# Attention plan: the second pass of each turn placed from 0.85 to 1.82 turns instead of 1.0 to 1.97

### What does this kernel compute?

```python
h = _layernorm(x) * (1 + ca) + sa
q, k, v = (h @ Wq, h @ Wk, h @ Wv)            # 16, 4 and 4 heads of 64
q, k = _apply_rope(q, cos, sin), _apply_rope(k, cos, sin)
scores = einsum('bkgqd,bkpd->bkgqp', qg, k) * scale
scores = where(causal, scores, -1e30)
out = einsum('bkgqp,bkpd->bkgqd', softmax(scores), v)
x = x + ga * (out @ Wo)
...                                           # experts, selective scan, experts
```

### Which lines change?

Four constants of the plan move together: start and end of the second pass, and (`OUT`) the time of the output projection and of the re-read of the input. `LATE` is relative to `S2_END` and stays. The exponentials, GpSimd's sums and the normalisation are placed relative to these steps and move with them. First scores, rotations, values and the transposes of the maxima keep their places.

```diff
-S2_START, S2_END, LATE, OUT = 1.0, 1.97, 0.033, 2.05
+S2_START, S2_END, LATE, OUT = 0.85, 1.82, 0.033, 1.90
```

### Where does the old version spend its time?

The page is one execution under the profiler, slowest core; times in us unless marked ns, Lnnn a source line. Parts: engine busy times, 40 slices in busy tenths (PEclk is TensorE's granted clock), DMA queues, the critical chain, the costliest instruction groups (busy, mean ns, idle before and its releaser), DMA issues. The chain is left out here.

```text
span 1739.9 us, 26896 instructions
## 1 busy us (share of the span) xinstructions
PE 1486.6 (85%) x8683; PEld 992.4 (57%) x8683; DVE 1224.1 (70%) x2820; ACT 797.0 (46%) x1384; POOL 1175.2 (68%) x1037
## 2 busy tenths in 40 slices
PE   4799899999999999999999998989976646544994
PEld 3355556665555755655755656888853313313994
DVE  6976766666777576776576623666469998995774
ACT  2146445345444346444344443534466766532441
POOL 3277677667777677777577775454668565877774
PEclk7699999999999999999999999998988868675997
DMA  6253443333332311322222103023466554533336
GB/s 176 61 110 72 81 91 74 86 67 93 74 86 46 77 37 38 74 60 52 50 46 61 41 13 90 9 63 101 112 169 162 126 141 126 136 112 115 91 94 175
DMA packets 129233, 151.72 MB, mean 87 GB/s; under 512 B 15827, under 2 KB 88927, under 8 KB 128712
## 3 DMA queue, kind: packets, MB, share of 16 engines
q1 hardware_dynamic: 121928, 135.40, 32.9%
q0 software_dynamic: 7168, 14.62, 2.8%
HBM read 65.56 MB, written 34.21 MB: 57 GB/s over the span
## 5 line engine op out<-in xcount | busy, mean ns | idle before, releaser
L860 DVE CUSTOM_DVE_ANT_0 ring<-ring,mask 128x128 f32<-128x128 f32 (+7 forms) x512 | 384.7, 769 | 196.9 <-PE ring L714 131.1
L947 ACT ACTIVATE prob<-ring 128x512 f32<-128x512 f32 x576 | 317.4, 598 | 300.3 <-PE ring L731 299.0
L999 POOL TENSOR_TENSOR acc<-acc,prob 128x512 f32<-128x512 f32 x272 | 347.9, 1279 | 87.6 <-ACT prob L947 65.0
L747 PE MATMUL ps_o<-prob,v 128*64 128x256 f32 x2304 | 281.8, 386 | 1.1 <-issue 0.7
L730 PE MATMUL ring<-x,k 128*128 128x512 f32 x576 | 264.0, 458 | 5.4 <-ACT prob L947 5.4
L731 PE MATMUL ring<-x,k 128*128 128x512 f32 x576 | 227.0, 394 | 0.0
L996 POOL TENSOR_TENSOR acc<-prob 128x512 f32<-128x512 f32 x144 | 183.7, 1276 | 41.3 <-ACT prob L947 40.0
L747 PEld LDWEIGHTS ps_o<-prob,v 128*64 128x64 f32 x2304 | 154.3, 137 | 98.2 <-issue 30.9
L3039 POOL TENSOR_TENSOR hc<-st,m_crep 128x1024 f32<-128x1024 f32 x64 | 149.8, 2342 | 75.4 <-DVE st L2725 66.0
L968 POOL TENSOR_TENSOR other<-other,sin 128x512 f32<-128x512 f32 x96 | 122.5, 1276 | 88.5 <-DVE ring L833 88.4
L730 PEld LDWEIGHTS ring<-x,k 128*128 128x128 f32 x576 | 107.9, 187 | 90.2 <-issue 57.0
(11 more groups left out here) (425 smaller groups left out, 3057.6 us busy)
## 6 DMA issues: line engine op xcount, KB each, us to landing
x<-other SPq DMA_DIRECT2D x256, 128.0 KB, 2.3
x_rep<-u_mem SPq DMA_DIRECT2D x64, 512.0 KB, 4.7
x<-rot SPq DMA_DIRECT2D x128, 128.0 KB, 2.3
sorted_in<-zeros SPq DMA_DIRECT2D x3, 1548.0 KB, 11.7
e_sorted<-sorted_in SPq DMA_DIRECT2D x18, 258.0 KB, 3.5
sorted_out<-e_hid SPq DMA_DIRECT2D x18, 256.0 KB, 2.3
slots_in<-zeros SPq DMA_DIRECT2D x2, 2192.0 KB, 15.1
c_rows<-slots_in SPq DMA_DIRECT2D x16, 274.0 KB, 3.2
```

Of the source, the lines that this page charges most:

```text
L747: mm = e.matmul(ps_o[s * D:(s + 1) * D, qb % 2 * 2 * P:(qb % 2 + 1) * 2 * P], v[g % 2][:, kb, :], prob[i % NPROB][:, s * 2 * P:(s + 1) * 2 ...
L860: e.tensor_tensor_reduce(ps, ps, mask, 1.0, -3.0 * NEG, ALU.add, ALU.min, neg_m[g % 2][:, c, h, qb % QPC:qb % QPC + 1]).then_inc(s1_max.se ...
L947: e.activation(prob[i % NPROB][:, :], banks(("s2",) + key, BANK), ACT.Exp, scale=-1.0).then_inc(s2_exp.sem, 1)
L999: e.tensor_tensor(total[:, :], total[:, :], tile[:, :], ALU.add).then_inc(summed.sem, 1)
```

### How fast was the old version?

| | |
|---|---|
| time, median of 3 runs | 1740.18 us (1739.44 to 1740.85) |
| profiled execution: its own time, its span | 1741.59 us, 1739.9 us |
| PE busy in the span | 1486.6 us (85%) |
| DVE, ACT, POOL busy | 1224.1 (70%), 797.0 (46%), 1175.2 us (68%) |
| mean granted TensorE clock | 0.92 |
| 32 transposes of row maxima (L721), first and last start | 46.0 and 1020.1 us |
| PE waiting for DVE's row maxima (L713 behind L860) | 10.0 us in 10 waits |

### What happened to the run time?

The kernel now needs 2.8% more time.

The changed kernel takes 1787.68 us (median of 5 runs, 1786.21 to 1794.61) against 1740.18 us: ratio 1.0283, 95% interval 1.0268 to 1.0299, 47.5 us slower. The profiled execution is the slowest of the five, with a span of 1792.8 us against 1739.9 us, so the traces differ by 52.9 us.

The account below looks back on a forecast made before the run. TensorE was taken to bound the steady turns; 16 waits of 1.2 to 2 us, 19 to 32 us in all, less 6.4 us at the ends, were put at about +14 us: 1752 us predicted, between 1733 and 1770.

Parts of the forecast that it names:

- TensorE bounds the steady turns: In the steady turns TensorE was taken as the bound, 72.38 of 74 us busy at full clock.
- TensorE stands still about 1.3 us in each turn: Second scores from query block 4 on wait for their maxima in 16 turns; 1.2 to 2 us each, 19 to 32 us.
- a chain of 5.1 us: From the second maxima's transpose through ScalarE's copy and four transfers to the last row landing: 5.1 us, an estimate.
- a distance of 3.8 us: From that transpose to the first second score needing it: 0.061 turns or 3.8 us, previously 0.21 turns or 13 us.
- The change adds no work: Whole kernel: each group's second scores, value products and sums only move 0.15 turns earlier against its first scores.
- a distance that shrinks with the shift: Steady turns: second scores move closer behind the second maxima's transpose, 13 us to 3.8 us, so TensorE waits.
- The gain at the ends, 6.4 us: Head and tail: 0.15 turns at 60 and 45 us traded for a joint turn of 62.3 us, giving 6.4 us back.

### Why was the prediction wrong?

The forecast was +12 us (1752 us, from 1733 to 1770), and slower as the likeliest side. The side was right, and that was luck: the wait that was to carry it brought nothing measurable. The size was not right (47.5 us). In short: the loss lies in the 15 steady turns (939.4 us before, 990.9 after), and the main cause that the runs show is that the shift deals out anew which bank of PSUM each TensorE step writes. Those steps share a ring of six banks, and a step stands still until another engine has read what its bank held. With nothing but this assignment altered, the kernel before took 50 us more and the changed kernel 18 us less. A group's first scores find the maximum of each query row; its second scores, which run between the first scores of the next group, need those maxima.

**TensorE bounds the steady turns: held.** It was busy 96% of them before and 94% after, and the busy times of the other engines hardly moved (the longest, GpSimd's, 685 us in either kernel).

**"TensorE stands still about 1.3 us in each turn" for the second set of row maxima: the step that failed.** The 1.3 us were a chain of 5.1 us (transpose, ScalarE's copy, four transfers) less a distance of 3.8 us. The distance came out right: 4.0 us where nothing is waited for. The chain was too long: it is 4.3 us in a steady turn. The copy starts 0.32 us behind the transpose's start there, not 0.67 us as in the last turn, from which the chain was read. And the transfer was taken to land 2.3 us after the start of its issue, from the row of the 128 KB transfers, where those of the maxima have 2 KB: in the last turn the fourth was issued from 1081.15 to 1081.72 us and the score that needed it started at 1082.86, so at most 1.7 us from the start of the issue. Then what reached TensorE was 0.3 us in 12 turns, none in three and about 1.9 us in the last, some 5.4 us in all, where the forecast had 19 to 32 us. And with the wait taken away altogether (the first half's maxima sent into both halves of the operand) the kernel took 1788.4 us against 1787.7 us. The forecast's own sum was loose as well: 19 to 32 us less 6.4 is 13 to 26 us, and 1752 us lies just below its low end.

**"The change adds no work" and so the rest stays as it is: the step that was missing.** The plan's times do more than set distances. They set the one order in which TensorE merges two passes, and the kernel derives from them which PSUM bank each step writes: it takes the bank expected to be free earliest and waits, at run time, for the reader of what the bank held. Moving one pass against the other changes both. The forecast put this at nothing, and the 15 steady turns grew by 51.5 us. The bank's part is shown by the runs that changed nothing else: with one number of the allocation altered in the kernel before (a first score taken to hold its bank for 0.06 turns instead of 0.05), and with every engine's list of instructions the same, the kernel took 1789.8 us, 50 us more and as slow as the change. With three such numbers altered in the changed kernel, again in the same order, it took 1769.9 us, 18 us less, and its steady turns became 19.8 us shorter. So at least 19.8 of the 51.5 us are the banks; for the rest there are only the estimates below. TensorE's visible waits for ring banks in the steady turns were 33.6 us (before), 54.7 us (after), 40.6 us (after with the other allocation) and 69.7 us (before with the other allocation). A count in the plan points the same way, but is too coarse to rank kernels by: of the 256 first scores that need two banks, 1 lands on a bank of the ring user just before it in the kernel before, 29 in the changed one, 19 in the changed one with the better numbers, yet only 9 in the kernel before with the other allocation, the slowest of them.

**That the cost would come from a distance that shrinks with the shift: wrong.** With a shift of 0.01 turns, where the maxima still stand 0.20 turns ahead, the kernel took 1758.2 us, 18 us more. Of the kernel before, two neighbours were tried, this shift and the other allocation, and both were slower.

**The gain at the ends, 6.4 us, was mis-sized and partly of the wrong sign.** The attention's tail gave 4.0 us back, where 0.15 turns at 45 us are 6.7 us. The head, priced at almost nothing (0.15 turns at 60 us go, 0.15 turns at 62.3 us come), cost 6.3 us. It was read as a stage with room on TensorE, since VectorE was the busier one. But the clock granted there was 0.50 (1.2 GHz) up to 79.1 us, and TensorE put five second scores in before it, from 69.9 to 76.9 us, ahead of a rotation that VectorE needed. VectorE stood idle 3.5 us for that rotation, where it had been 1.0 us, and fell from 8.99 to 4.80 us busy in the stretch of 70 to 80 us. Of the 6.3 us, 0.7 were already there at the first transpose (46.7 us against 46.0), where the plans do not yet differ. From the first transpose to the second the kernel before took 34.7 us, the changed one 40.3, and the changed one with the other allocation 39.1, so a little of it is again the banks: one of these second scores waited 1.4 us for the reader of its bank.

**What stays open.** The 51.5 us of the steady turns are not split cleanly. TensorE's idle time grew by 24.0 us, of which the visible waits for the ring are 21. The other 27.5 us are in the busy time of the same matmuls. Taking for each pair of neighbouring steps a slot near the shortest that the traces show, the new order itself costs 12 to 15 us more; that is an estimate, and no run changed the order alone. Measured against the same slots, the steps that start within 0.35 us of the end of their bank's last reader are late by 52 us in all before, by 77 us in the changed kernel, by 61 us in it with the other allocation and by 94 us in the kernel before with the other allocation; that too is an estimate. About 5 us go to the clock, by the granted clock over the steady turns (an estimate): in the changed kernel it dips for a few microseconds at four places in the 15 turns, in the kernel before at one. One of these, by stretch:

```profile
734.00:738.00 4.00, 2.43 (x10) 1.26 (x10) 3.47 (x7) 2.30 (x5) 3.47 (x3) 0.98 0.48 107
738.00:742.00 4.00, 4.00 (x22) 1.97 (x20) 2.08 (x4) 0.60 (x1) 1.54 (x2) 0.59 0.68 149
```

TensorE was busy only 2.43 of 4 us, and in the next 4 us it was granted 0.59 on average (for most of them the lower level, 1.2 GHz). The Trainium skill, "Perfetto Trace Analysis", section "Matmul Optimizations", says that this engine scales power with its use, so that matmuls should run back to back; these two rows agree. What is left, some 10 us, has no source that the runs show. A ring of seven banks (the sums over keys left out) made both kernels some 40 us faster and left a gap of 53 us, so even this does not separate the order's share from the allocation's: any new order is also a new deal of the banks. The new order with an allocation tuned for it, which would bound the order's cost from above, was tried at one setting only (1769.9 us).

### What carries over to other kernels?

Where buffers are assigned at build time from a schedule, a change of the schedule is also a change of the assignment. Price it as such: look in the plan for steps that land on a buffer whose reader has hardly begun, before and after, but time it as well, since such counts missed the size here (20 to 30 us expected for the other allocation, 50 measured). Re-tune the assignment with every shift before judging the shift. A single point tells little of a trend: try a neighbour (here 0.01 turns) and a second assignment first. In the view of waits, a producer that waits for an engine whose result it doesn't use is waiting for a buffer.

### What did the runs show of the hardware that was not expected?

- Small transfers landed sooner than the page's median of large ones: the last of four transfers of 2 KB each was in use at most 1.7 us after its issue started (1.1 us after the issue's end), where the 128 KB ones land 2.3 us after the start of theirs.
- One more bank in the ring was worth 42 us of 1740 (2.4%) in a kernel whose TensorE showed as busy 96% of its steady turns (904.6 of 939.4 us; the sums over keys are left out in the kernel with seven banks). The busy share hid part of what waiting costs: the visible ring waits fell by 26.1 us (33.6 to 7.5), and the steady turns became 39.0 us shorter.
- With the same instructions in the same order on every engine, and only other banks of the ring written, the same 5407 matmuls showed 922.1 us busy instead of 904.6, beside 36.3 us more idle time.
